# Both layer norms applied by ScalarE, and the last down product over 128 rows

## What was changed

VectorE no longer applies the norms as (x - mean) * rstd. GpSimd makes two more 128x1 or 128x2 values in each step, -mean and shift = -mean * rstd, and ScalarE applies each norm as x * rstd + shift, at the end of its step. `rstd` gets a second buffer, so GpSimd no longer waits for the norm of the step before ahead of `rstd`, but waits for it ahead of `neg_mean`. In the block loop, the fifth down product takes all 128 rows of `hid_lo` and `w_rest` in place of 64, which adds the low times low term.

```diff
@@ gpsimd, batch(r, u)
                     g.tensor_tensor(var[:, u % 2, both], mv[:, u % 2, both, 1], eps_col[:, both],
                                     ALU.add).then_inc(var_done, 1)
+                    if on(r, u, 0):
+                        wait_alone(pool, xn_done, i + 1)
+                    if on(r, u, -4):
+                        wait_alone(pool, xn2_done, i - 3)
+                    g.tensor_scalar(neg_mean[:, u % 2, both], mv[:, u % 2, both, 0], -1.0, None,
+                                    ALU.mult).then_inc(neg_mean_done, 1)
                     pool.wait_ge(var_done, i + 3)
-                    if on(r, u, 1):
-                        pool.wait_ge(xn_done, i + 2)
-                    if on(r, u, -3):
-                        pool.wait_ge(xn2_done, i - 2)
-                    g.tensor_tensor(rstd[:, both], var[:, u % 2, both], minus_half[:, both],
+                    g.tensor_tensor(rstd[:, u % 2, both], var[:, u % 2, both], minus_half[:, both],
                                     ALU.pow).then_inc(rstd_done, 1)
+                    pool.wait_ge(neg_mean_done, i + 3)
+                    wait_alone(pool, rstd_done, i + 3)
+                    g.tensor_tensor(shift[:, u % 2, both], neg_mean[:, u % 2, both], rstd[:, u % 2, both],
+                                    ALU.mult).then_inc(shift_done, 1)
@@ tensor, blocks(r, u)
                         (hid_hi[:, v % 2, 1, :], w_rest[:, rest]),
                         (hid_lo[:, v % 2, 0, :], w_hi[:, first]),
-                        (hid_lo[0:FB, v % 2, 1, :], w_rest[0:FB, rest]),
+                        (hid_lo[:, v % 2, 1, :], w_rest[:, rest]),
@@ scalar, batch(r, u)
+                if on(r, u, 2):
+                    if on(r, u, 1):
+                        act.wait_ge(x_turned, i + 2)
+                    act.wait_ge(shift_done, i + 3)
+                    s.activation(xn[:, :], x1[:, bass.ds(i + 2, 1), :].rearrange("p o d -> p (o d)"), ACT.Identity,
+                                 scale=rstd[:, u % 2, 0:1], bias=shift[:, u % 2, 0:1]).then_inc(xn_done, 1)
+                if on(r, u, -2):
+                    if at(r, u, 3):
+                        act.wait_ge(pads_stored, 32)
+                    if on(r, u, -4):
+                        act.wait_ge(x2_turned, i - 3)
+                        act.wait_ge(xn2_stored[u % 2], 32 * r + 16 * ((u - 4) // 2 + 1))
+                    act.wait_ge(shift_done, i + 3)
+                    s.activation(xn2[:, u % 2, :], x1[:, bass.ds(i - 2, 1), :].rearrange("p o d -> p (o d)"),
+                                 ACT.Identity, scale=rstd[:, u % 2, 1:2],
+                                 bias=shift[:, u % 2, 1:2]).then_inc(xn2_done, 1)
-            over_batches(act, batch, 1, 3)
+            over_batches(act, batch, 2, 3)
@@ vector, batch(r, u)
-                if on(r, u, 2):
-
-                    dve.wait_ge(rstd_done, i + 3)
-                    if on(r, u, 1):
-                        dve.wait_ge(x_turned, i + 2)
-                    v_.tensor_scalar(xn[:, :], x1[:, i + 2, :], mv[:, u % 2, 0, 0:1], rstd[:, 0:1],
-                                     ALU.subtract, ALU.mult).then_inc(xn_done, 1)
...
-                if on(r, u, -2):
-
-                    dve.wait_ge(rstd_done, i + 3)
...
-                    v_.tensor_scalar(xn2[:, u % 2, :], x1[:, i - 2, :], mv[:, u % 2, 1, 0:1],
-                                     rstd[:, 1:2], ALU.subtract, ALU.mult).then_inc(xn2_done, 1)
```

More of the change, by code:

```diff
@@ L134, in xattn_moe_kernel @@
             var = sb("var", [P, 2, 2], F32, a)
-            rstd = sb("rstd", [P, 2], F32, a)
+            rstd = sb("rstd", [P, 2, 2], F32, a)
+            neg_mean = sb("neg_mean", [P, 2, 2], F32, a)
+            shift = sb("shift", [P, 2, 2], F32, a)
             top = sb("top", [P, 1], F32, a)
@@ L256, in xattn_moe_kernel @@
         var_done = sem("var_done")
+        neg_mean_done = sem("neg_mean_done")
         rstd_done = sem("rstd_done")
+        shift_done = sem("shift_done")
         xn2_done = sem("xn2_done")
@@ L846, in batch @@
                 if on(r, u, -2):
+                    if on(r, u, -4):
+                        dve.wait_ge(neg_mean_done, i + 1)
                     wait_alone(dve, bn2_done, i - 1)
@@ L862, in batch @@
                 if on(r, u, 3):
+                    if on(r, u, 1):
+                        dve.wait_ge(neg_mean_done, i + 2)
                     wait_alone(dve, bn1_done, i + 4)
                     v_.bn_aggr(mv[:, (u + 3) % 2, 0, :], bn_a[:, (u + 3) % 2, :]).then_inc(mv1_done, 1)
-                if on(r, u, 2):
-                    dve.wait_ge(rstd_done, i + 3)
-                    if on(r, u, 1):
-                        dve.wait_ge(x_turned, i + 2)
-                    v_.tensor_scalar(xn[:, :], x1[:, i + 2, :], mv[:, u % 2, 0, 0:1], rstd[:, 0:1],
-                                     ALU.subtract, ALU.mult).then_inc(xn_done, 1)
                 if at(r, u, -2):
```

## The program it belongs to

```python
def _layernorm(x, axis=-1, eps=1e-05):
    m = jnp.mean(x, axis=axis, keepdims=True)
    v = jnp.var(x, axis=axis, keepdims=True)
    return (x - m) / jnp.sqrt(v + eps)

def xattn(h, ctx, mask):                     # one head of width 512
    scores = jnp.einsum('bsd,bmd->bsm', h, ctx) / sqrt(512)
    scores = jnp.where(mask[:, None, :], scores, -1e30)
    readout = jnp.einsum('bsm,bmd->bsd', jax.nn.softmax(scores, axis=-1), ctx)
    return jnp.where(jnp.any(mask, axis=-1)[:, None, None], readout, 0)

def ffn(x, w_router, w_gate, w_up, w_down):  # top 2 of 8 experts
    scores = jnp.einsum('bsd,ed->bse', x, w_router)
    topk_scores, topk_idx = jax.lax.top_k(scores, 2)
    weights = jnp.sum(jax.nn.softmax(topk_scores)[..., None] * jax.nn.one_hot(topk_idx, 8), axis=-2)
    hidden = jax.nn.silu(einsum('bsd,efd->bsef', x, w_gate)) * einsum('bsd,efd->bsef', x, w_up)
    return jnp.einsum('bsef,edf,bse->bsd', hidden, w_down, weights)

x = x + xattn(_layernorm(x), ctx, mask)
x = x + ffn(_layernorm(x), ...)
```

## Baseline

| what | before |
|---|---|
| median of 3 runs | 320.55 us (320.52 to 321.0) |
| profiled execution | 320.07 us, span 318.3 us |
| busy share of the span | PE 81%, VectorE (DVE) 57%, GpSimd (POOL) 55%, ScalarE (ACT) 45% |
| busy in 48 to 64 us (16 us) | DVE 15.21, PE 12.43, ACT 8.51, POOL 8.49; DMA share 0.69 |
| busy in 200 to 250 us (50 us) | PE 50.00, POOL 29.77, ACT 21.92, DVE 17.43; DMA share 0.68 |
| L870 (first norm), 30 to 92 us | x8, mean 1432 ns |
| ACT idle before the exponential L736, 30 to 92 us | 24.0 us over ten batches, released by DVE neg_top L845 |
| w_lo L460 on POOL, 30 to 92 us | x16, mean 1293 ns |
| rstd L444 on POOL, 30 to 92 us | x10, mean 689 ns |

### One profiled run, no edit

How to read it: one execution, slowest core, us unless ns; L and a number is a source line. 1 busy time by engine, 2 the same in 40 slices (tenths; PEclk the granted TensorE clock), 3 DMA queues, 4 the chain that set the end, 5 groups by cost and what they waited for, 6 DMA issues and landing times.

```text
span 318.3 us, 5949 instructions
## 1 busy us (share of the span) xinstructions
PE 257.9 (81%) x1429; PEld 203.4 (64%) x1430; DVE 181.5 (57%) x449; ACT 143.0 (45%) x352; POOL 174.0 (55%) x203
## 2 busy tenths in 40 slices
PE   0887788778878504479999999999999999999940
PEld 0755466456555401268888888888888888888820
DVE  4999999999988789923433333333333333333310
ACT  1784664565464137023444444444444434444420
POOL 6586665566465038233475565666465556656231
PEclk9999999999999655569999999999999999999985
DMA  5986776676521690043676776667667575766533
GB/s 196 376 264 233 258 229 214 227 231 210 206 103 69 234 359 1 7 128 72 122 130 106 136 132 115 124 126 132 112 119 132 108 132 123 132 110 121 68 45 54
DMA packets 24242, 47.68 MB, mean 150 GB/s; under 512 B 3040, under 2 KB 4064, under 8 KB 24224
## 3 DMA queue, kind: packets, MB, share of 16 engines
q0 software_dynamic: 8736, 20.45, 35.6%
q1 hardware_dynamic: 15488, 27.02, 24.8%
HBM read 28.33 MB, written 19.14 MB: 149 GB/s over the span
## 4 chain that ended last, share of the span: by engine, by line
PE 57%; DVE 21%; issue 7%; DMA 5%; ACT 5%; POOL 2%; POOLq 1%; SPq 1%; DVEq 0%; ACTq 0%
PE ps_gu L666 17%; PE ps_y L696 15%; PE ps_gu L672 8%; PE ps_xg L706 7%; DVE xn L895 6%; PE ps_s L559 4%; DVE hot_row L992 3%; DMA out<-y,slot_token 3%; DVE bn_b L842 3%; DVE x L823 2%; PE ps_h L648 2%; ACT xn_t L745 2%; DMA router_w<-router_t 1%; DVE xn L870 1%; ACT ctx_t L743 1%
## 5 line engine op out<-in xcount | busy, mean ns | idle before, releaser
L534 POOL DMA_INDIRECT out<-y,slot_token x39 | 61.8, 1585 | 32.6 <-SPq L407 25.0
L529 POOL DMA_INDIRECT xg<-xn_rows,slot_token x39 | 38.5, 987 | 54.6 <-PE ps_xg L706 47.3
L1048 DVE TENSOR_TENSOR xg_lo<-ps_xg,xg_hi 128x512 fp32r<-128x512 f32 x39 | 27.0, 692 | 69.9 <-ACT xg_hi L803 69.9
L666 PE MATMUL ps_gu<-w_hi,xg_hi 128*128 x156 | 59.8, 383 | 0.0
L666 PE MATMUL ps_gu<-w_lo,xg_hi 128*128 x156 | 53.0, 340 | 0.0
L795 ACT ACTIVATE y<-ps_y,gate_slot 128x512 f32<-128x512 f32 x39 | 26.8, 688 | 44.9 <-PE ps_y L696 43.6
L460 POOL TENSOR_TENSOR w_lo<-w_stage,w_hi 128x512 fp32r<-128x512 f32 (+1 forms) x32 | 41.3, 1292 | 6.5 <-ACT w_hi L726 6.2
L672 PE MATMUL ps_gu<-w_hi,xg_lo 128*128 x156 | 33.8, 339 | 0.0
L1038 DVE TENSOR_TENSOR hid<-act_g,ps_gu 128x128 f32<-128x128 f32 x39 | 11.3, 289 | 36.8 <-ACT act_g L788 36.8
L788 ACT ACTIVATE act_g<-ps_gu 128x192 f32<-128x192 f32 x39 | 12.9, 330 | 41.2 <-PE ps_gu L672 41.2
L706 PE MATMUL ps_xg<-ident,xg 128*128 128x128 f32 x156 | 26.4, 294 | 5.4 <-DMA xg<-xn_rows,slot_token 5.4
(11 more groups left out here) (149 smaller groups left out, 508.9 us busy)
## 6 DMA issues: line engine op xcount, KB each, us to landing
w_stage<-weights SPq DMA_DIRECT2D x32, 256.0 KB, 3.2
xn_rows<-xn SPq DMA_DIRECT2D x17, 256.0 KB, 2.2
x<-x SPq DMA_DIRECT2D x16, 256.0 KB, 2.9
ctx_in<-ctx SPq DMA_DIRECT2D x16, 256.0 KB, 3.2
out<-x SPq DMA_DIRECT2D x4, 1024.0 KB, 8.2
rest_stage<-rest_weights SPq DMA_DIRECT2D x16, 64.0 KB, 2.5
xg<-xn_rows,slot_token POOLq DMA_INDIRECT x39, 3.4
out<-y,slot_token POOLq DMA_INDIRECT x39, 4.8
```

The source lines that it names most:

```text
L529: g.indirect_dma_start(out=xg[:, (b + 3) % 2, :], out_offset=None, in_=xn2_rows[:, :], in_offset=bass.IndirectOffsetOnAxis(ap=slot_token[: ...
L534: g.indirect_dma_start(out=out[:, :], out_offset=bass.IndirectOffsetOnAxis(ap=slot_token[:, b - 2:b - 1], axis=0), in_=y[:, b % 2, :], in_ ...
L666: t.matmul(ps_gu[:, u % 2, 0:2 * F], xg_hi[:, u % 2, k, :], w[:, bass.ds(e * WGU + k * 2 * F, 2 * F)], start=(k == 0 and w is w_hi), stop= ...
L1048: v_.tensor_tensor(xg_lo[:, v % 2, :, :], ps_xg[:, v % 2, :, :], xg_hi[:, v % 2, :, :].bitcast(F32), ALU.subtract).then_inc(g_lo, 1)
```

## On the chip

Change in run time: -5.9%.

The changed kernel takes 302.75 us (median of 4 runs, 299.93 to 303.53); the kernel before takes 320.77 us beside it. The ratio on record is 0.9406, with a 95% interval of 0.9359 to 0.9454; the two medians by themselves give 0.944. The forecast was 303 us.

A forecast was written before the change was run, and what follows sets the result against it. The prediction took VectorE as the batch loop's bound, then ScalarE after the change, and TensorE as the block loop's. Its sum was 320.5 - 9.5 (ten batch steps) - 8 (39 blocks) = 303 us, between 297 and 310.

The forecast's parts named there:

- The norms mostly waited for GpSimd: Batch loop: VectorE's norms of 1.53 and 1.43 us are mostly waiting for GpSimd's `w_lo` of 1.29 us.
- ScalarE becomes the bound at 5.2 us a step: Batch loop: ScalarE's work of 3.75 us plus two norms at 0.65 us makes 5.05; taken as 5.2 us a step.
- friction: Batch loop: allowance for ScalarE as bound with TensorE close behind, taking the step from 5.05 to 5.2 us.
- its way to slower: Batch loop: neg_top-to-exponential chain closes through ScalarE's order, step 6.8 us; 64-row product free; ends at 327 us; slower 0.03.
- GpSimd itself was put near 4.5 us a step: Batch loop: GpSimd gets two small operations and stays near 4.5 us a step.
- TensorE close behind with 4.8 us a step: Batch loop: TensorE needs 12.43/16 of the 6.15 us step, or 4.8 us, just behind ScalarE.
- Ten steps save 9.5 us: Batch loop: ten steps, each falling from 6.15 to 5.2 us, save 9.5 us.
- fill and drain stay even: Fill and drain around the batch steps: a norm loses its `w_lo` wait but pays for `shift`, about even.
- a wait for `w_lo` that the norm would lose: Fill and drain: a norm there no longer waits for `w_lo`, set against the cost of `shift`; no separate size.
- The 64-row product costs two gaps, in and out: Block loop, TensorE: tile-shape changes cost 0.08 + 0.18 = 0.26 us a block; 0.21 taken, 8 us over 39 blocks.

## Review

### Why the prediction was right, and where its terms were off

**The main cause.** The gain has two independent parts of about the same size. With the norms on ScalarE and the product left at 64 rows, the kernel takes 313.29 us against 320.91; with the 128 rows alone, 311.33 us. The first part is that VectorE, the bound of the batch loop, lost two norms of 1.53 and 1.43 us, and the step fell from 6.15 to 5.33 us. The second is that TensorE, the bound of the block loop, no longer changes between tiles of 128 and of 64 rows, and the block period fell from 4.27 to 3.94 us.

**The norms mostly waited for GpSimd: right.** The prediction read this from norms that begin inside GpSimd's `w_lo` subtraction of 1.29 us and end just after it. With that subtraction cut to 64 columns, the same norms on VectorE took 0.54 and 0.52 us. The Trainium skill, page "SBUF — State Buffer", section "Who interferes with whom", says that a VectorE `tensor_scalar` in its two-port form and a GpSimd instruction contend for a pair of ports, which whichever starts first holds for its whole length; the traces here agree, with 1.53 against 0.54 us.

**ScalarE becomes the bound at 5.2 us a step: right in the engine, and the step 0.13 us too low.** ScalarE is busy 15.18 of 16 us. The 5.2 us were 5.05 us of its own work and 0.15 us of friction. Both sizes were off. With GpSimd's first low part of a step moved behind `shift`, ScalarE never waits and the step is 4.94 us, so its own work is 4.94. (A norm, priced as a copy of its size at 0.65 us, costs 0.70 to 0.72 us from its start to the next start; the rest of the work, priced at 3.75 us, takes about 3.5 us.) What lies on top in the changed kernel is 0.39 us, of which ScalarE is seen to wait 0.27 us for `shift`. That wait comes from a closed chain: weight copy on ScalarE, low part, var, neg_mean, rstd and shift on GpSimd, the two norms, the next weight copy. The prediction feared such a closed chain as its way to slower, though one that comes to GpSimd through VectorE's statistics and not through the low part; a chain of this kind exists, but costs 0.39 us a step, not 1.6. GpSimd itself was put near 4.5 us a step and is busy 12.35 of 16 us, or 4.1 us a step.

**TensorE close behind with 4.8 us a step: wrong.** With GpSimd's subtraction cut to 64 columns most steps took 4.1 to 4.7 us, with all the products of a step in them, and TensorE had no idle time in steps of 4.20 us. The 4.8 us came from TensorE's busy time, which counts each product to the end that is shown for it. That is more than it needs: in the block loop a product shown as 0.40 us long is followed by the next after 0.24 us. The term did not enter the sum.

**Ten steps save 9.5 us, and fill and drain stay even: 7.6 us.** The ten steps up to the last score product took 61.4 us before and take 53.2 us now, so they save 8.2 us; the 1.3 us that are missing are the 0.13 us a step. The last score product comes 8.3 us earlier (86.53 in place of 94.80 us), but the first transposes of the block loop only 7.6 us: about 0.7 us was lost between them, 0.6 us of it in the drain. In the drain each norm is on the path alone. From the start of `rstd` to the first transpose it took 105.06 to 106.24 us before, 1.2 us, and takes 96.55 to 98.57 us now, 2.0 us, since `shift` and a longer norm lie between. The prediction set against these a wait for `w_lo` that the norm would lose, but the last norm had none to lose: it took 0.55 us.

**The 64-row product costs two gaps, in and out: right, and undersized.** The prediction found 0.26 us a block and credited 0.21, because part of the gap ahead of the transposes might have belonged to them. It did not: both gaps vanished whole, 0.08 and 0.18 us, and another 0.05 us came from the gap between the transposes and the next block's first product (0.41 us before, 0.36 after). The period fell by 0.33 us. With the 64-row product issued twice, the period grew by only 0.24 us, one plain product, which shows that the change of tile is what costs. The Trainium skill, page "TensorEngine Tiling (Array Packing)", section "Key Properties", says that a change of tiling mode drains TensorE; the traces fit this, with weight loads that stand idle 0.36 us ahead of the 64-row product and 0.24 us behind it.

**What was given back in the block loop.** 37 periods at 0.33 us are 12.2 us, and the starts of the transposes drew together by 10.0 us. About 1.1 us of the rest lies in the first two blocks, 10.0 us long in place of 9.57. TensorE's granted clock in 2 us stretches, changed kernel first:

```profile
132.00:134.00 2.00, 2.00 (x8) 2.00 (x7) 0.69 (x1) 0.13 (x1) 0.74 (x1) 0.50 0.64 184
134.00:136.00 2.00, 2.00 (x12) 1.97 (x11) 0.20 (x1) 0.46 (x2) 0.00 (x0) 0.75 0.26 86
```

The kernel before:

```profile
138.00:140.00 2.00, 1.96 (x7) 1.65 (x8) 0.88 (x2) 1.17 (x2) 1.51 (x2) 0.50 0.22 29
140.00:142.00 2.00, 2.00 (x13) 1.97 (x12) 0.51 (x1) 0.00 (x0) 0.37 (x1) 0.93 0.62 201
```

In both kernels TensorE has stood idle for 5.2 or 5.3 us when the first transposes start at a granted clock of 0.50 (1.2 GHz). The clock rises to 1.00 (2.4 GHz) 5.8 us after them in the changed kernel and 3.5 us after them before. The first block is longer the later it rises, in one execution of each kernel:

| kernel | clock rises after | first block |
|---|---|---|
| before | 3.5 us | 5.04 us |
| before, 64-row product twice | 3.6 us | 5.11 us |
| norms on ScalarE alone | 3.9 us | 5.32 us |
| changed, low part behind `shift` | 4.5 us | 5.55 us |
| before, GpSimd's subtraction cut to 64 columns | 5.2 us | 5.86 us |
| changed | 5.8 us | 6.05 us |
| 128 rows alone | 6.5 us | 6.32 us |

So the loss there goes with the time at the lower clock. An estimate from these rows: 2.3 us more at half the clock cost 1.2 us, close to the 1.1 us. The number of rows does not decide it, as a kernel with the 64-row product lies at 5.2 us and one with 128 rows at 4.5 us; what sets the moment of the rise is open. Another 1.1 us lies in four later blocks of 4.0 to 4.4 us. The two longest, 4.39 and 4.33 us, fall between 150 and 170 us, where ScalarE waited for a store of `y` to land (us in total, times, longest):

```profile
ACT y L822 <- DMA out<-y,slot_token: 5.8, 4, 2.1
```

Before, this wait came once in the whole loop, for 1.3 us. That the shorter period uncovered it is what the traces suggest: the blocks stretch with the 128 rows alone too, and not with the norms alone. No run took the stores away, so this stays unproven.

**The sum.** Forecast: 9.5 + 8 = 17.5 us. Measured in the profiled executions: 7.6 + 10.1 = 17.7 us. That the total fits this closely is luck: the two misses, 1.9 us too much and 2.1 us too little, cancel.

### What to carry to other kernels

When an operation's duration follows a neighbour's on another engine, price it by the same instruction where it runs alone: here 0.54 us of work stood behind 1.5 us. Moving the operation away and moving the neighbour out of its way are two different cures, and the second deserves a look too. How much of the gain it would give here is not shown, as the run that shortened the neighbour also left out its work. On a full TensorE, one product of another tile shape among equal ones costs a gap on either side, here 0.33 us in a period of 4.27; filling it up to the common shape was free, as the 64 further rows already lay in memory. And where a chain of small operations closes on itself, the order of its links matters too: moving one 1.27 us subtraction behind `shift` took 0.39 us off each step.

### What the runs showed of the hardware that was not expected

GpSimd waits as well. `neg_mean`, two elements in each partition, takes 0.39 to 0.47 us in nine steps of the changed kernel, where it starts while VectorE subtracts two tensors for `w_rest` and ends with it, and 0.22 us in nine steps of the kernel with the low part behind `shift`, where it does not. So a few elements on GpSimd can be held up on a closed chain by a subtraction on VectorE that is itself off it.

VectorE's subtraction of two tensors can wait like the norm: 0.42 us alone, 1.50 us when it starts just after GpSimd's `w_lo`.

On ScalarE a norm with scale and bias from memory takes 0.80 us where a plain copy of as many elements takes 0.62 us, both from SBUF to SBUF. Of two norms in a row the second starts 0.72 us after the first, so the length shown is more than what each costs.
